# State-space stage: a table of slots for the side work, own banks for exponents and projections

**Profiler page.** One profiled execution on the slowest core, in us unless ns is written; L12 is line 12 of the kernel. 1 busy time (PEld: TensorE's weight loads), 2 busy tenths in 40 slices (PEclk: granted clock), 3 DMA queues, 4 the chain that ended last, 5 costly groups with the idle time before them and its releaser, 6 DMA issues.

```text
span 994.6 us, 14755 instructions
## 1 busy us (share of the span) xinstructions
PE 807.5 (81%) x5680; PEld 527.0 (53%) x5680; DVE 584.1 (59%) x1188; ACT 381.4 (38%) x653; POOL 220.8 (22%) x210
## 2 busy tenths in 40 slices
PE   1577777599799799656999898998667786899998
PEld 0334443258577578543444454343445464677776
DVE  5666642544445457635787888568567653545443
ACT  1124334101434345234455555454124344444442
POOL 4200000123442322141110111011311201432432
PEclk9889988799899899866899999699778788799999
DMA  8000001000121221000000000000000001222231
GB/s 311 28 2 1 3 1 49 1 0 21 57 70 62 65 63 33 9 0 5 5 4 5 4 4 6 3 5 4 1 2 2 1 2 50 75 85 64 82 95 41
DMA packets 17831, 32.77 MB, mean 33 GB/s; under 512 B 5819, under 2 KB 9787, under 8 KB 17494
## 3 DMA queue, kind: packets, MB, share of 16 engines
q1 hardware_dynamic: 17762, 31.83, 10.3%
HBM read 29.85 MB, written 1.05 MB: 31 GB/s over the span
## 4 chain that ended last, share of the span: by engine, by line
PE 60%; DVE 20%; issue 10%; ACT 5%; POOL 3%; DMA 1%; SPq 0%; DVEq 0%; ACTq 0%; POOLq 0%
PE bank L1355 13%; PE bank L1379 8%; PE bank L1394 5%; PE bank L1117 3%; PE bank L1455 3%; PE bank L1302 3%; PE bank L1453 3%; DVE s_xn L1526 2%; PE bank L1317 2%; DVE s_arena L1598 2%; PE bank L1246 2%; PE bank L1493 2%; PE bank L1400 2%; PE bank L1189 1%; POOL s_rstd L727 1%
## 5 line engine op out<-in xcount | busy, mean ns | idle before, releaser
L779 POOL TENSOR_TENSOR s_wl<-s_wmoe,s_wh 128x768 fp32r<-128x768 f32 x54 | 99.2, 1839 | 175.8 <-ACT s_wh L949 175.8
L898 ACT ACTIVATE s_arena<-bank 128x512 f32<-128x512 f32 x96 | 56.7, 597 | 107.3 <-PE bank L1222 56.8
L1717 DVE TENSOR_TENSOR s_act<-bank,s_sg_moe 128x512 f32<-128x512 f32 x54 | 37.3, 692 | 83.1 <-PE bank L1355 76.5
L1598 DVE TENSOR_REDUCE s_arena<-bank 128x2 f32<-128x512 f32 (+1 forms) x96 | 64.7, 687 | 34.0 <-PE bank L1193 17.3
L1355 PE MATMUL bank<-s_xh,s_wh 128*128 128x512 f32 x216 | 73.3, 422 | 9.0 <-POOL s_wl L779 9.0
L961 ACT CAST s_ah<-s_act 128x512 fp32r<-128x512 f32 x54 | 33.6, 621 | 102.6 <-DVE s_act L1722 79.3
L1355 PE MATMUL bank<-s_xl,s_wh 128*128 128x512 f32 x216 | 70.2, 408 | 0.0
L1379 PE MATMUL bank<-s_wh,s_ah 128*128 128x256 f32 x216 | 66.4, 308 | 2.8 <-DVE s_al L1728 2.8
L1355 PE MATMUL bank<-s_xh,s_wl 128*128 128x512 f32 x216 | 68.5, 399 | 0.0
L1752 DVE SCALAR_TENSOR_TENSOR s_arena<-s_arena,s_convw 128x256 f32<-128x256 f32 x144 | 67.9, 513 | 0.6
L1818 DVE TENSOR_TENSOR s_arena<-s_arena 128x512 f32<-128x512 f32 x64 | 43.4, 686 | 37.7 <-ACT s_arena L1058 37.5
(11 more groups left out here) (224 smaller groups left out, 1702.6 us busy)
## 6 DMA issues: line engine op xcount, KB each, us to landing
s_wmoe<-in_wF SPq DMA_DIRECT2D x28, 384.0 KB, 3.1
s_wmoe<-in_wC SPq DMA_DIRECT2D x26, 384.0 KB, 3.1
s_win<-in_win SPq DMA_DIRECT2D x1, 2112.0 KB, 10.4
s_x<-in_x SPq DMA_DIRECT2D x4, 256.0 KB, 3.4
s_early<-in_ctxT SPq DMA_DIRECT2D x1, 1024.0 KB, 9.5
s_ctxn<-in_ctx SPq DMA_DIRECT2D x1, 1024.0 KB, 12.2
s_arena<-s_arena SPq DMA_DIRECT2D x64, 6.0 KB
out_x<-s_x SPq DMA_DIRECT2D x4, 256.0 KB, 2.8
```

The source lines that it names most:

```text
L779: g.tensor_tensor(wl[:, w % NS_, :], wmoe[:, w % NW, :], wh[:, w % NS_, :], ALU.subtract).then_inc(wl_ready, 1)
L898: a.activation(PT[:, p % NPT, :], AR[n % 3][:, :], ACT.Exp).then_inc(a_read, 1)
L1598: v.tensor_reduce(nM[:, q, h0:h0 + heads], V[n % 2][:, :].rearrange("p (h k) -> p h k", h=heads), AX.X, ALU.max, negate=True).then_inc(v_r ...
```

**Old kernel.**

| | before |
|---|---|
| median of 3 runs | 995.61 us (993.46 to 995.78) |
| profiled execution | 996.49 us |
| its span | 994.6 us |
| TensorE matmul busy | 807.5 us, 81% |
| VectorE busy | 584.1 us, 59% |
| ScalarE busy | 381.4 us, 38% |
| GpSimd busy | 220.8 us, 22% |
| mean granted TensorE clock | 0.902 |

**Reference program.**

```python
A_cum = jnp.cumsum(A, axis=-1)
Lm = jnp.exp(segsum(A))
Y_diag = jnp.einsum('bcshn,bczhn,bhcsz,bczhp->bcshp', Cm, Bm, Lm, X)
...
states = jnp.einsum('bcshn,bhcs,bcshp->bchpn', Bm, decay_states, X)
...
Y_off = jnp.einsum('bcshn,bchpn,bhcs->bcshp', Cm, states, state_decay_out)
return (Y_diag + Y_off).reshape(b, l, h, p)
```

**Change tried.** The list now has a slot for each group of 16 a unit. Two tables, `UNIT_SLOTS` and `PAIR_SLOTS`, give every piece of side work its slot, the second number in `UNIT_SLOTS` the unit that it belongs to. The pieces are split by engine: TensorE's part (`y_t`, `cb`, `din`, ...), ScalarE's copies (`ysc`, `stc`, `ev`, ...) and VectorE's part (`cbc`, `yo`, `yfs`, ...) have slots of their own. VectorE's multiply (`mul`) runs two slots behind the exponents (`MUL_LAG`), and `exp` stands behind the side work of its slot. The exponents get two banks of their own (`S`, banks 2 and 3), the projections and the transposes of X one (`R`, bank 6); the transposes of B go to bank `T`. The projections of a pair, of the gate and of the output are issued in two halves, in neighbouring slots. CB of a unit moves from the unit before into slot 0 of its own unit.

```diff
-LAST_UNIT = (5, "y_t"), (7, "dy_t"), (9, "dy")
-NEXT_UNIT = (6, "at"), (8, "dz"), (10, "zs"), (12, "xt"), (13, "cb")
-PAIR_AT = 1, 4, 9
 LAG = 5
+MUL_LAG = 2
+UNIT_SLOTS = ((0, "cb", 0), (3, "state", 0), (3, "at", 1), (6, "y_t", -1), (7, "dz", 1), (8, "dz2", 1), (9, "dy_t", -1),
+              (12, "dy", -1), (13, "dy2", -1), (14, "xt", 1), (15, "xt1", 1),
+              (4, "atc", 1), (5, "ysc", -1), (7, "stc", 0), (10, "yfc", -1), (11, "zth", 1), (15, "xtc", 1), (15, "xtp", 1),
+              (16, "xt1c", 1),
+              (1, "cbc", 0), (4, "yo", 0), (7, "yfs", -1), (9, "zt", 1), (12, "zsm", 1), (14, "dx", -1))
+PAIR_SLOTS = (((1, "din"), (2, "din2"), (3, "ev"), (5, 1), (6, 2), (8, 3), (9, "th"), (10, "silu")),
+              ((4, "din"), (5, "din2"), (6, "ev"), (9, 1), (10, 2), (11, 3), (12, "th"), (13, "silu")),
+              ((10, "din"), (11, "din2"), (12, "ev"), (13, 1), (14, 2), (15, 3), (16, "th"), (18, "silu")))
...
     def din(m):
-        steps.append(("din", "D", divmod(m, PAIRS)))
+        steps.extend((kind, "D", divmod(m, PAIRS)) for kind in ("din", "din2", "ev"))
...
             for u in range(units + 1):
+                for p, kind, other in UNIT_SLOTS:
+                    v = u + other
+                    if not 0 <= v < units or (other == 1 and v == 0):
+                        continue
+                    if kind == "state" and v % 2 == 0:
+                        p += 3
+                    if (kind in ("stc", "xt1", "xt1c") and v % 2) or (kind == "yo" and v % 2 == 0):
+                        continue
+                    put(NHG * u + p, kind, v)
+                for n, marks in enumerate(PAIR_SLOTS):
+                    pair = divmod(FIRST_PAIRS + len(PAIR_SLOTS) * u + n, PAIRS)
+                    for p, kind in marks:
+                        if pair[0] < B:
+                            put(NHG * u + p, "tap" if kind in (1, 2, 3) else kind, (*pair, kind) if kind in (1, 2, 3) else pair)
+            for slot in range(NHG * (units + 1)):
+                u, p = divmod(slot, NHG)
+                if u < units:
+                    steps.append(("ssd", s, (u, p)))
+                if 0 <= slot - LAG < NHG * units:
+                    steps.append(("scan", s, divmod(slot - LAG, NHG)))
+                if 0 <= slot - MUL_LAG < NHG * units:
+                    steps.append(("mul", s, divmod(slot - MUL_LAG, NHG)))
+                steps.extend(slots.get(slot, []))
+                if u < units:
+                    steps.append(("exp", s, (u, p)))
+                if nxt == "E" and u == units - 1 and p in FIRST_SPLITS:
+                    steps.extend((kind, nxt, (0, FIRST_SPLITS.index(p))) for kind in ("qkv_split", "q_rest"))
                 b, c = divmod(u, NT)
-
-                beside = {}
-                if u:
-                    for hg, kind in LAST_UNIT:
-                        beside[hg] = [(kind, s, u - 1)]
-                if u < units:
-                    beside.setdefault(0, []).append(("state", s, u))
-                for n, hg in enumerate(PAIR_AT):
-                    pair = divmod(FIRST_PAIRS + len(PAIR_AT) * u + n, PAIRS)
-                    if pair[0] < B:
-                        beside.setdefault(hg, []).append(("din", s, pair))
-                        for k in range(1, KS):
-                            beside.setdefault(hg + k, []).append(("tap", s, (*pair, k)))
-                        beside.setdefault(hg + KS, []).append(("th", s, pair))
-                        beside.setdefault(hg + KS + 1, []).append(("silu", s, pair))
-                if u + 1 < units:
-                    for hg, kind in NEXT_UNIT:
-                        beside.setdefault(hg, []).append((kind, s, u + 1))
-                for hg in range(NHG if u < units else LAST_UNIT[-1][0] + 1):
-                    if u < units:
-                        steps.append(("ssd", s, (u, hg)))
-                    elif hg == 0:
-                        steps.append(("ssd_end", s, units))
...
+        S = bank[2:4]
+        R = bank[6]
...
+                elif kind == "exp":
                     u, hg = i
-                    n = at["A"]["ssd", s, u, hg]
                     k = NHG * u + hg
-                    act.wait_ge(a_full, n + 1)
+                    act.wait_ge(e_full, k + 1)
 
                     if k >= NM:
                         act.wait_ge(m_used, k - NM + 1)
-                    a.activation(M[k % NM], AR[n % 3][:, :], ACT.Exp).then_inc(a_read, 1)
...
+            def s_bank(*key):
+                n = at["S"][key]
+                if n >= 2:
+                    pe.wait_ge(e_read, n - 1)
+                return S[n % 2]
+
+            def r_bank(*key):
+                if at["R"][key]:
+                    pe.wait_ge(r_read, at["R"][key])
+                return R
+
...
                     pe.wait_ge(t_read, at["T"]["lt", s, b] + 1)
-                    for h in range(2):
-                        ct = 2 * j + h
-                        for k in range(KD):
-                            ins = mm(bk[:, h * L:(h + 1) * L], win[:, k, ct * P:(ct + 1) * P],
-                                     xnT_of(s)[:, k, b * L:(b + 1) * L], start=(k == 0), stop=(k == KD - 1))
+                    for k in range(KD):
+                        mm(bk[:, 0:L], win[:, k, 2 * j * P:(2 * j + 1) * P],
+                           xnT_of(s)[:, k, b * L:(b + 1) * L], start=(k == 0), stop=(k == KD - 1))
+                elif kind == "din2":
+                    b, j = i
+                    bk, full = (T, t_full) if PAIRS * b + j < beside_c else (R, r_full)
+                    ct = 2 * j + 1
+                    for k in range(KD):
+                        ins = mm(bk[:, L:2 * L], win[:, k, ct * P:(ct + 1) * P],
+                                 xnT_of(s)[:, k, b * L:(b + 1) * L], start=(k == 0), stop=(k == KD - 1))
                     ins.then_inc(full, 1)
...
-                    bk = a_bank("ssd", s, u, hg)
+                    bk = s_bank("ssd", s, u, hg)
 
                     mm(bk[:, :], identb[:, :], maskt[:, :].unsqueeze(1).to_broadcast([P, HG, P]),
                        start=True, stop=False, skip_group_check=True)
                     mm(bk[:, :], rows_z[:, hg, :], rows_s[:, :, hg, :], start=False, stop=True,
-                       skip_group_check=True).then_inc(a_full, 1)
-                    k = NHG * u + hg - LAG
-                    if k >= 0:
-                        scan(s, *divmod(k, NHG))
-                elif kind == "ssd_end":
-                    for k in range(NHG * i - LAG, NHG * i):
-                        scan(s, *divmod(k, NHG))
+                       skip_group_check=True).then_inc(e_full, 1)
...
+                elif kind == "mul":
                     u, hg = i
...
-                    dve.wait_ge(a_read, at["A"]["ssd", s, u, hg] + 1)
+                    dve.wait_ge(e_read, NHG * u + hg + 1)
                     m = M[(NHG * u + hg) % NM].rearrange("p (h z) -> p h z", h=HG)
                     v.tensor_tensor(m, m, CBs[:, u % 2, hg // (NV // NG):NG:NG // HG, :], ALU.mult).then_inc(m_ready, 1)
```

More of the change, by code:

```diff
@@ L241, in schedule @@
             steps.append(("dt_in", s, 0))
-            chain = ["dt", "acum", "at", "ddt"]
+            chain = ["dt", "acum", "at", "atc", "ddt"]
             for m in range(beside_c, FIRST_PAIRS):
@@ L247, in schedule @@
                 if m == beside_c:
-                    steps.append(("dz", s, 0))
+                    steps.extend((kind, s, 0) for kind in ("dz", "dz2", "zt"))
                 taps(m)
@@ L252, in schedule, with put @@
             silu(FIRST_PAIRS - 1)
-            if beside_c:
-                steps.append(("cb", s, 0))
             steps.extend((kind, s, 0) for kind in chain)
-            for kind in ("zs", "xt") + (() if beside_c else ("cb",)):
-                steps.append((kind, s, 0))
+            steps.extend((kind, s, 0) for kind in ("zth", "zsm", "xt", "xtc", "xtp", "xt1", "xt1c"))
             units = B * NT
+            slots = {}
+            def put(slot, kind, key):
+                slots.setdefault(slot, []).append((kind, s, key))
@@ L276, in schedule @@
-                if u + 1 < units:
-                    for hg, kind in NEXT_UNIT:
-                        beside.setdefault(hg, []).append((kind, s, u + 1))
-                for hg in range(NHG if u < units else LAST_UNIT[-1][0] + 1):
-                    if u < units:
-                        steps.append(("ssd", s, (u, hg)))
-                    elif hg == 0:
-                        steps.append(("ssd_end", s, units))
-                    steps.extend(beside.get(hg, []))
-                    if nxt == "E" and u == units - 1 and hg in FIRST_SPLITS:
-                        steps.extend((kind, nxt, (0, FIRST_SPLITS.index(hg))) for kind in ("qkv_split", "q_rest"))
@@ L287, in schedule @@
-                if c == 0 and b:
+                for p, kind, other in UNIT_SLOTS:
[12 more added lines that the diff above has]
```

(111 more changed lines are left out.)

3 lines of the change are left out of this document (1 added, 2 removed).

**Estimate beforehand.** The prediction took TensorE to bound the state-space stage, with only its waits able to shrink: about 15 us less, 3 us back, net -12 us on 995.6, so 984 us, range 975 to 994.

**Outcome.** The kernel needs nearly the same time, 0.43% less.

| | before | after |
|---|---|---|
| median of 20 runs | 996.98 us | 992.67 us |
| ratio, 95% interval | | 0.9957 (0.9945 to 0.9968) |
| profiled execution | 996.49 us | 990.70 us |
| its span | 994.6 us | 988.9 us |
| TensorE matmul busy | 807.5 us | 810.5 us |

The change is faster, by 4.3 us where 12 were forecast. Of the kernel before, one of these 20 runs, and 11 of the 29 and 2 of the 17 beside the experiments, took 1005 us or more, those of the experiments at a mean granted clock of 0.882 to 0.888 against 0.893 to 0.903 in its other runs; no profile shows one of them.

A forecast was written before the change was run, and what follows sets the result against it.

The forecast's parts named there:

- TensorE sets the pace, only waits can shrink: State-space stage, 460 to 700 us: TensorE busy 18 to 19 of most 20 us; only its 20.3 us of waits can shrink.
- Projections in halves add nothing in matmuls: Projections of the state-space stage, issued in halves: no added matmuls, so nothing was put in the sum for them.
- The waits, 15 us less and 3 us more: TensorE's waits in the state-space stage: about 15 us of 20.3 removed, 3 us come back, net -12 us.
- The wait of the accumulator's transposes: Transposes of a unit's output directly behind ScalarE's accumulator copy: a group of matmuls between them removes 9 of 10.3 us.
- The incoming-state matmuls: These matmuls move from just behind the copies of CB to three slots later: 4 of 4.4 us gone.
- The output transposes and the multiplies: Transposes two slots from VectorE's product, multiply two slots behind: 2 of the remaining 5.6 us gone.
- The stall of projections whose bank ScalarE has not yet evicted: In two units slot 3's eviction waits for VectorE's slot 4 product; with late exponentials, about 1.5 us each, 3 us.
- The clock stands beside the sum: Granted clock, 0.57 in 620:640, some 8 us lost: a denser order may lose or meet drops; only the range carries it.
- The way to slower, evictions that hold the exponentials on two banks: ScalarE's side work ahead of exponentials: 15 evictions holding TensorE 1.2 us each add 18 us, ending at 1002; slower 0.13.

**Why the prediction was right in direction and wrong in size.**

The forecast was 984 us, a gain of 12 us on 995.6; measured were 992.67 against 996.98 us, a gain of 4.3 us. The time fell into the range of 975 to 994, 1.3 us from its end; the gain was about a third.

**Main cause.** What the new order saved in waits was mostly taken back by TensorE itself. Inside the loop over the 128 groups (16 in each of 8 units) TensorE's waits fell from 15.9 to 7.3 us, but its busy time rose from 218.4 to 225.4 us, and so the loop shrank only from 234.3 to 232.7 us. The largest single part of what came back is the granted clock: time at 1.2 GHz, half speed, rose in the loop from 32 to 39 us. That is worth some 2.9 us, estimated from two units with the same work at either clock, where TensorE was busy 5.8 us longer for 13.8 us at half speed. The other 4.1 us are TensorE's own work, some 2 us of it for the cutting of projections in halves.

Three runs showed that the clock can decide what such an edit is worth. In the changed kernel the longest stall left is that of a projection in units 1 and 3. With the state matmuls and VectorE's product one slot earlier there, which takes it out, these two units became 8.1 us shorter, 2.3 of it waits and the rest TensorE's busy time at a clock of 1.00 in place of 0.90. But units 5 and 7 became 15.3 us longer at clocks of 0.63 and 0.59, 62 us of the loop ran at half speed in place of 39, and the kernel was level with before (1.0002). With 17 us of dead projections added to that kernel in units 5 to 7, which have no pair projections of their own, half-speed time fell to 8 us and the kernel became faster (0.9917). And the old kernel in which only the accumulator's transposes and the output steps behind them came one slot later had 19 us at half speed and came out at 0.9886, better than the whole change (0.9957), though TensorE waited 12.3 us in its loop.

Point by point:

- *TensorE sets the pace, only waits can shrink.* The first half held: in units 2, 4 and 6, at full clock, TensorE is busy for the whole of the unit after the change. The second half is the step that failed. It put any change of TensorE's own time at nothing, and this time grew by 7.0 us in the loop, from 218.4 to 225.4 us, with the stage's matmuls the same in number and size. Besides the clock and the cut projections, 1.3 us came with the last unit, as the CB of the first unit moved from a stretch in which TensorE waited anyway into the loop.
- *Projections in halves add nothing in matmuls.* True of the count, not of the time: with whole projections the units at full clock took 28.4 in place of 28.7 to 28.8 us and 22.9 in place of 23.1, some 2 us in eight units by these rows.
- *The waits, 15 us less and 3 us more.* The wait of the accumulator's transposes went as forecast (10.3 to 0.8 us). The incoming-state matmuls were to lose 4 of the 4.4 us that they waited for the copies of CB and lost 2.6: those copies moved too, out of the unit before into slot 1, two slots ahead of the matmuls. The output transposes and the multiplies were to lose 2 of 5.6 us and lost 0.9; 4.7 us of these lay behind the last group, where the order cannot help much. In all, 14.8 of the 20.3 us that were counted lay in the loop. The stall of projections whose bank ScalarE has not yet evicted, put at 3 us, took 4.2. Net in the loop -8.6 in place of -12.
- *The clock stands beside the sum.* It had to stand in it. The drop that was pointed out, at the start of unit 5, came back in the changed kernel (0.74 over that unit in both), and units 0 and 3 lost 0.05 of clock each.
- *The way to slower, evictions that hold the exponentials on two banks.* In the changed kernel that wait is 0.8 us. It came, 5.9 us in three waits, when the projections were made whole again: the halves prevent most of it, and this is what they are paid for.

What is shown for the changed stage itself is -1.6 us in the loop and 0.9 us behind it (from the last group's exponents to the last addition to x: 15.7 us before, 14.8 after). The rest of the 4.3 us was not traced to a step: the stages that the change doesn't touch differ by some us between profiles of one kernel (456.2 and 458.7 us up to the loop in two profiles of the changed kernel). Also open is why a shift in units 1 and 3 lets the clock fall in units 5 and 7; it was only shown that it does, and that added projections in units 5 to 7 prevent it. Whether they do so by their work or by filling the two waits of 1.2 and 0.7 us at which those falls began, no run separates.

**What to carry to other kernels.**

Where a stage is bound by TensorE, read the granted clock unit by unit beside the waits, and take the worth of a reordering from units at full clock; what the others will do is a term of its own, which can be as large as the waits. Count waits only inside the loop that the change can reach. If removed waits bring no time, compare half-speed time first, and try whether added matmuls in thin stretches, or a less ambitious edit, keep the clock.

**What the runs showed of the hardware.**

Added work made a kernel faster: with 18 dead half projections, 0.95 us each, units 5 and 7 ran at a clock of 1.00 in place of 0.63 and 0.59. The Trainium skill, "TensorE: Matmul & The Clock Gate", section "What's actually happening", says that "the default state is throttled, and activity releases the throttle"; these two runs agree. One stretch does not, and there the measurement decides: in unit 7 without the added work TensorE was busy 26.39 of 26.40 us and its clock stayed at 0.50. What that unit lacked beside units 1 to 4 is pair projections; but unit 6 of the same run lacks them too and ran at 1.00, so this alone is not the cause.

The section "HAM oscillation — how this bites in real kernels" of that page of the Trainium skill ties the falls to idle gaps of TensorE. The traces agree in so far as each of the 24 falls in the loops of eight profiles began in a wait of 0.7 to 2.9 us or at most 2.6 us behind one. Other waits as long, four of 1.76 us in the kernel before among them, were followed by none.

The fall of the clock within the loop repeats: two profiled executions of the changed kernel agreed in the clock of each unit within 0.01, and in the loop within 0.1 us.
